# A graph-attention kernel: the drain of a finished block moves ahead of the fourth step's masking

## The diff under test

`take_out(b - 1)` is called before the fourth step's `masked` instead of after it. `denominators` is no longer called at the end of `take_out` but after the eighth step's `masked` and addition.

```diff
@@ take_out
                     nc.vector.transpose(turned_squares(bank), psum[:, bank, :]).then_inc(acc_free, 1)
                     if bank == 1:
                         take_sums(b)
-                denominators(b)
@@ VectorE's block_of_rows
                 for k in range(U):
                     n = b * T + k
+                    if k == 3 and not first:
+                        take_out(b - 1)
                     if first and k == 0:
                         first_masked()
                     else:
                         masked(n, k, k, 16 * (b * Q + 1))
-                    if k == 3 and not first:
-                        take_out(b - 1)
                     if k > 0:
@@
                     if k == 1 and not first:
                         partial_sums(b - 1)
+                    if k == U - 1 and not first:
+                        denominators(b - 1)
```

## The program it belongs to

```python
h = relu(layernorm(x))                       # x: 8192 x 256, float32
Wh = h @ W                                   # W: 256 x 256
s1, s2 = Wh @ a[:256, 0], Wh @ a[256:, 0]
e = leaky_relu(s1[:, None] + s2[None, :], 0.01)
e = where(adj > 0, e, -9e15)                 # adj: 8192 x 8192, int32, about 1 in 256 set
out = x + Wh + softmax(e, axis=1) @ h
```

## Where the time went without the edit

| what | value |
| --- | --- |
| time, median of 3 runs | 1507.44 us (1507.05 to 1507.96) |
| the profiled execution: its time, its span | 1506.46 us, 1504.7 us |
| TensorE matmul, busy | 1478.6 us (98%) |
| VectorE, busy | 1406.8 us (93%) |
| ScalarE, busy | 1373.3 us (91%) |
| GpSimd, busy | 1308.7 us (87%) |
| chain that ended last: share of TensorE, VectorE, ScalarE | 88%, 4%, 2% |
| VectorE idle before L780, most of it for ScalarE L517 | 62.7 us, 56.9 us |
| ScalarE idle before L539, most of it for TensorE L1084 | 77.3 us, 68.9 us |
| GpSimd idle before L399, most of it for ScalarE L539 | 130.8 us, 124.0 us |
| granted TensorE clock, mean | 0.999 |

### Profiler output for the unedited kernel

The page is one execution under the profiler, slowest core; times in us unless marked ns, Lnnn a source line. Parts: engine busy times, 40 slices in busy tenths (PEclk is TensorE's granted clock), DMA queues, the critical chain, the costliest instruction groups (busy, mean ns, idle before and its releaser), DMA issues.

```text
span 1504.7 us, 25716 instructions
## 1 busy us (share of the span) xinstructions
PE 1478.6 (98%) x6603; PEld 1222.8 (81%) x6603; DVE 1406.8 (93%) x1950; ACT 1373.3 (91%) x1899; POOL 1308.7 (87%) x568
## 2 busy tenths in 40 slices
PE   6999999999999999999999999999999999999998
PEld 5878888888888888888888888888888888888886
DVE  7879999999999999999999999999999999999996
ACT  7989988899889998899989998899998999899984
POOL 2569988889989899898998899898998989988995
PEclk9999999999999999999999999999999999999999
DMA  9885655555855577555765568555675557655682
GB/s 325 278 292 198 214 191 191 200 196 198 218 188 202 191 205 210 205 198 191 200 208 196 195 199 219 187 203 191 201 211 207 195 195 200 210 178 195 200 218 85
DMA packets 127741, 307.83 MB, mean 205 GB/s; under 512 B 34240, under 2 KB 61120, under 8 KB 127696
## 3 DMA queue, kind: packets, MB, share of 16 engines
q1 hardware_dynamic: 98544, 299.91, 57.9%
q0 software_dynamic: 29152, 7.37, 5.8%
HBM read 282.07 MB, written 25.20 MB: 204 GB/s over the span
## 4 chain that ended last, share of the span: by engine, by line
PE 88%; DVE 4%; issue 3%; DMA 2%; ACT 2%; SPq 0%; DVEq 0%; POOL 0%; ACTq 0%
PE psum L1084 28%; PE psum L1078 28%; PE psum L1080 28%; PE psum L1012 2%; DVE ring L780 2%; DMA x_sb<-x 1%; ACT psum L517 1%; DVE psum L797 1%; DMA x_plus_hw<-ring 1%; PE psum L1002 1%; ACT p_hi L539 0%; DVE acc L831 0%; PE psum L1116 0%; PE psum L1033 0%; DVE ring L902 0%
## 5 line engine op out<-in xcount | busy, mean ns | idle before, releaser
L399 POOL TENSOR_TENSOR p_lo<-ring,p_hi 128x1024 fp32r<-128x1024 f32 x512 | 1246.5, 2486 | 130.8 <-ACT p_hi L539 124.0
L1078 PE MATMUL psum<-p_hi,node_hi 128*128 128x512 f32 x2048 | 797.9, 390 | 0.4 <-ACT p_hi L539 0.4
L1080 PE MATMUL psum<-p_hi,node_lo 128*128 128x512 f32 x2048 | 796.8, 389 | 0.0
L780 DVE SCALAR_TENSOR_TENSOR ring<-psum,f,ring 128x512 f32<-128x512 f32 x1022 | 719.2, 745 | 62.7 <-ACT psum L517 56.9
L517 ACT ACTIVATE psum<-r_buf,neg_f,f 128x512 f32<-128x512 f32 x1022 | 753.4, 767 | 20.1 <-DVE ring L780 19.1
L797 DVE TENSOR_TENSOR psum<-psum,ring 128x1024 f32<-128x1024 f32 x504 | 615.7, 1222 | 0.1
L539 ACT ACTIVATE p_hi<-ring 128x1024 fp32r<-128x1024 f32 x511 | 541.3, 1059 | 77.3 <-PE psum L1084 68.9
L1084 PE MATMUL psum<-p_lo,node_hi 128*128 128x512 f32 x2048 | 551.6, 389 | 1.6 <-POOL p_lo L399 1.6
L1084 PEld LDWEIGHTS psum<-p_lo,node_hi 128*128 128x128 f32 x2048 | 384.3, 188 | 82.2 <-POOL p_lo L399 2.4
L1078 PEld LDWEIGHTS psum<-p_hi,node_hi 128*128 128x128 f32 x2048 | 384.4, 188 | 81.6 <-ACT p_hi L539 0.9
L1080 PEld LDWEIGHTS psum<-p_hi,node_lo 128*128 128x128 f32 x2048 | 384.5, 188 | 79.2
(11 more groups left out here) (93 smaller groups left out, 204.5 us busy)
## 6 DMA issues: line engine op xcount, KB each, us to landing
ring<-adj_t SPq DMA_DIRECT2D x256, 1024.0 KB, 4.7
out<-ring SPq DMA_DIRECT2D x18, 512.0 KB, 3.1
x_sb<-x SPq DMA_DIRECT2D x16, 512.0 KB, 5.7
x_plus_hw<-ring SPq DMA_DIRECT2D x16, 512.0 KB, 4.3
out<-acc POOLq DMA_DIRECT2D x28, 256.0 KB, 4.5
r_buf<-r_rows SPq DMA_DIRECT2D x7, 512.0 KB, 5.4
ring<-x_plus_hw SPq DMA_DIRECT2D x1, 1024.0 KB, 5.5
wx<-w SPq DMA_DIRECT2D x4, 64.0 KB, 2.8
```

Of the source, the lines that this page charges most:

```text
L399: nc.gpsimd.tensor_tensor(p_lo[:, k % LS, :], ring_f[:, k, :], p_hi[:, k % HS, :].bitcast(F32), ALU.subtract).then_inc(p_lo_ready, 1)
L780: nc.vector.scalar_tensor_tensor(out=ring_f[:, k, columns], in0=psum[:, W0 + half, :], scalar=f1[:, bass.ts(jt, 1)], in1=ring[:, k, column ...
L1078: nc.tensor.matmul(psum[:, bank, :], node_hi[:, jt, features(bank)], p_hi[:, jt % HS, columns(bank)], start=(jt == 0), stop=False)
L1080: nc.tensor.matmul(psum[:, bank, :], node_lo[:, jt, features(bank)], p_hi[:, jt % HS, columns(bank)], start=False, stop=False)
```

## A guess before measuring

The prediction took TensorE to set the main loop's pace, waiting at seven boundaries for VectorE's drain of bank 0. With 6.7 us or 5.7 us lost there, it reckoned 1507.4 - 6.2 = 1501.2 us, range 1500.2 to 1504.6.

## Measured

Change in run time: -0.48%.

| | before | after |
| --- | --- | --- |
| time, median | 1507.44 us (1507.05 to 1507.96) | 1500.30 us (1499.25 to 1501.12) |
| ratio, 95% interval | | 0.9952 (0.9938 to 0.9967) |
| profiled execution: time, span | 1506.46 us, 1504.7 us | 1501.12 us, 1499.4 us |
| VectorE, busy | 1406.8 us | 1413.9 us |

The account below looks back on a forecast made before the run.

Parts of the forecast that it names:

- TensorE bounds the loop, so a wait saved at the boundary is time saved: Main loop: TensorE sets the pace, its waits for other engines small outside the seven block boundaries; 5.7 us wait there.
- The size: 0.80 to 0.96 us per boundary were forecast: Seven block boundaries: 0.96 us lost at each by matmul starts, 6.7 us in all, or 5.7 us by waits; 6.2 subtracted.
- the table of waits: Profile before the change: TensorE's seven boundary waits for VectorE's drain of bank 0, 5.7 us in all.
- Bank 0 would be free before TensorE asks, and banks 2 and 3 in time for the new block: Block boundary: bank 0 free near 792.9, asked for at 793.28; bank 3 drained by about 795.3, written no earlier than 795.6.
- About 3 us of slack behind the later masked pass: Fourth step: GpSimd's low part ends about 2 us later, at 801; TensorE needs it near 804.3, about 3 us slack.
- VectorE would wait for banks 1 to 3 about as long as the denominators had taken (0.54 us): Inside the drain: these waits take about the 0.54 us the denominators free; fifth masked pass starts near 797.8 as before.
- The rival, that VectorE stands in the drain and the late masked pass starves TensorE in the fourth and fifth steps: Steps four and five: half a microsecond more per boundary would give 1511 us; chance of slower 0.03.
- VectorE's work is the same, only reordered: VectorE at the boundary: nothing is removed from its work, only the order changes.

## Review

### Why the prediction was right

**The main cause.** TensorE sets the pace, and at each of seven block boundaries it stood behind VectorE's drain of the finished banks, which VectorE began only after the fourth step's masked passes of 1.40 us. With the drain ahead of them TensorE crosses a boundary in 3.45 us instead of 4.52 us (from bank 2's products in the last step to the next block's first low product). Seven times 1.07 us is 7.5 us, and 7.1 us were measured. With the drain alone moved the kernel took 1500.07 us, as good as the whole change's 1500.30 us; with the denominators alone moved it took 1507.06 us, as good as the kernel before (1507.40 us beside it).

The crossings account for every kernel that was run. In the last two the fold of the partial row sums is left out with its small matmul, and another instruction of the same size stands in for VectorE's copy of the sums.

| what was changed | crossing, us | 7 x its difference to before | measured difference |
| --- | --- | --- | --- |
| drain and denominators (the change) | 3.45 | -7.5 | -7.1 |
| drain alone | 3.45 | -7.5 | -7.3 |
| denominators alone | 4.51 | -0.1 | -0.3 |
| bank 0's drain alone ahead, the rest behind | 4.46 | -0.4 | -0.35 |
| no small matmul, stand-in copy slowed by GpSimd | 4.82 | +2.1 | +2.3 |
| no small matmul, stand-in copy from PSUM | 4.11 | -2.9 | -3.3 |

The crossing was read at the same boundary of each trace. Summed over all seven boundaries, the differences are -7.5, -7.5, 0.0, -0.6, +2.2 and -2.9 us in the order of the table. The differences of the medians are uncertain by some tenths of a microsecond.

**TensorE bounds the loop, so a wait saved at the boundary is time saved.** Held. It did not meet another engine's limit afterwards: its waits in the steps came to 2.0 us before the change, besides the seven, and 1.9 us after it. The Trainium skill, Perfetto Trace Analysis, section "Optimization Strategy", advises to find the gaps on the engine that bounds the kernel and what ends them; this case's traces agree, as the one gap on TensorE that came back at every block was the one worth 7 us. The share of TensorE's matmul time shows almost nothing of it: 1478.6 us busy before, 1477.8 us after. By the same page, section "Identifying the Most-Contended Engine", matmul busy time is no good measure of how near a kernel is to its limit, and the traces agree: the records are 0.39 us long at a pace of 0.227 us.

**The size: 0.80 to 0.96 us per boundary were forecast, 1.07 us came.** This term of the sum was too small: 6.2 us were forecast, 7.5 us show in the crossings and 7.1 us in the time. The forecast took the distance of the starts before the small matmul, 1.19 - 0.23 = 0.96 us, and averaged the sum with the table of waits (0.80 us). The table is a lower bound, because its idle time begins where the 0.39 us record ends, not where the next start was due. And behind a wait the next start is late too: the small matmul was followed after 0.25 us when TensorE had stood still, and after 0.14 us when it had not. 0.96 + 0.11 is 1.07 us.

**Bank 0 would be free before TensorE asks, and banks 2 and 3 in time for the new block.** Held. Bank 0's drain began at 791.23 in the trace after, as soon as VectorE's addition was done, and TensorE went on to the small matmul without a pause. Bank 3 was drained by 792.79 + 1.39 = 794.18, and the new block's first product for it started at 794.65. That more counts than bank 0, the one the profile named, was shown by the drain of bank 0 alone ahead of the masked passes: the kernel took 1507.05 us, since TensorE then started the new block 0.92 us late, behind VectorE's copy of the sums and so behind bank 1's drain. Banks 2 and 3 showed in the kernel before without its small matmul (with the stand-in copy from PSUM): there the first product on each of the four banks started only when that bank's drain had ended, bank 3's at 797.04 behind a drain that ended at 796.98.

**About 3 us of slack behind the later masked pass.** Held: 3.4 us between GpSimd's low part and TensorE's use of it. The stronger test is the kernel with the denominators also in front of the masked pass: GpSimd's idle time there grew from 2.80 to 3.69 us, and the time stayed.

**VectorE would wait for banks 1 to 3 about as long as the denominators had taken (0.54 us).** It waited less: drains and copy took 2.87 us from the first start to the next instruction (791.23 to 794.10), against 2.62 us before (793.49 to 796.11), so 0.25 us more and not 0.54 us. The rival, that VectorE stands in the drain and the late masked pass starves TensorE in the fourth and fifth steps, did not come: TensorE's waits for the low part are 1.5 us in all after the change and 1.6 us before it.

**VectorE's work is the same, only reordered.** Nothing was taken away, as forecast, but the new order made the work longer, which the forecast left out; it cost no time. VectorE's busy time rose by 7.1 us, 5.3 us of it in the instruction that keeps the lowest sum (L818, the first of the denominators' three, with two inputs and the output in SBUF): 0.15 us in its old place, 0.90 us at the eighth step. In the old place GpSimd happened to be idle (its pass had ended at 795.51 and the next began at 796.67), and at the eighth step it is not. The delay costs nothing where it falls: with the denominators alone moved, L818 took 0.90 us too, and the time was that of the kernel before. The move of the denominators is therefore not needed for the gain.

### What to carry to other kernels

Where the engine that bounds a kernel waits for a buffer to be emptied, look at what the emptying engine does just before; if that work has slack, put it behind, and check that slack by the distance from its end to its use. Reckon the gain by the distance of starts on the pipelined engine, a little beyond the wait too, and not by the table of waits. Move the whole group that stands behind the same delay: the drain of one bank of four gave 0.35 us of the 7.1 us, which is within the noise.

### What the runs showed of the hardware

A small VectorE instruction between SBUF tensors can wait for GpSimd. L818, a minimum of two SBUF tensors, works on 128 x 32 numbers. Its end followed the end of the GpSimd pass under way by about 0.05 us at every boundary of every kernel where one ran beside it. These are the rows of one boundary each; two more kernels with the denominators at the eighth step show 0.89 and 0.90 us:

| kernel | L818, us | its end | end of GpSimd's pass |
| --- | --- | --- | --- |
| before | 0.15 | 796.26 | none under way |
| drain alone moved | 0.55 | 794.04 | 793.99 |
| the change | 0.90 | 807.21 | 807.17 |
| no small matmul, copy from SBUF | 1.19 | 799.78 | 799.73 |
| no small matmul, copy from PSUM | 1.93 | 798.84 | 798.79 |

In the two kernels without the small matmul, the stand-in for VectorE's copy of the sums (L813) has the same size. With its input and its output in SBUF it took 0.87 us and ended 0.04 us behind GpSimd's pass; with its input in PSUM it took 0.15 us beside such a pass. The Trainium skill, SBUF — State Buffer, section "SBUF: two separate sides", says that VectorE and GpSimd share one pair of ports, which whoever starts first holds for the whole instruction, against a VectorE instruction with two SBUF inputs or in a mode that uses two ports; L818 agrees with that, and the largest cost seen is 1.93 us for 0.15 us of work, beside a GpSimd pass of 2.4 us. That the stand-in with one SBUF input ran in a mode that uses two ports is likely from its 0.87 us, but no trace shows the mode. The masked passes (L780) and the additions (L797), which have an input in PSUM, took 0.74 and 1.22 us beside GpSimd, the same as without it.
